# A graph-and-expert layer on one core: the store of a finished block moved into the next block, a small copy put ahead of a root, one subtraction cut in two

### What is the reference?

```python
w = softmax(feat @ Wr + br)                                   # router, one weight per node and expert
h = relu(bn(einsum('bfd,edh->bfeh', x, W1) + b1, ...))        # first layer
h = relu(bn(einsum('bfeh,ehk->bfek', h, W2) + b2, ...))       # second layer
y = einsum('bfeh,ehd->bfed', h, Wo) + bo                      # third layer
out = x + einsum('bfed,fe->bfd', y, w)
```

### What does the change do?

ScalarE no longer stores a block's result behind that block's last step. `store(fed - 1)` now stands at position 6 of the next block, behind the first `hidden`, the copy to `wt` and `root`; the register loads are taken out of it into `store_tiles`, at position 116 of the block before. The copy to `wt` is now `expert_weights`, at position 1, ahead of `root`. TensorE's `biases` goes from position 5 to 8 (ahead of the second half of `second`), VectorE's `o_begin` from half 2 to half 4. `hidden_low` becomes two subtractions of 128x512, each waiting for its own half of ScalarE's result, and `layer` waits for the low halves one by one. The closing loop has the same order: `hidden`, `expert_weights`, `store(fed - 1)`, `store_tiles`.

```diff
+            def store_tiles(fed):
+                for a in range(2):
+                    act.load(oregs[a * SUP:a * SUP + SIZES[fed]], order[0:1, a, AT[fed]:AT[fed] + SIZES[fed]])
             def store(fed):
                 for j in range(SIZES[fed]):
-                    act.load(oregs[0:1], order[0:1, 0, AT[fed] + j:AT[fed] + j + 1])
-                    act.load(oregs[1:2], order[0:1, 1, AT[fed] + j:AT[fed] + j + 1])
...
+            def expert_weights(fed):
+                act.wait_ge(sem("r_tp"), fed + 1)
+                act.copy(wt[:, 0:SIZES[fed] * P], bank(B_O, 0, SIZES[fed] * P)[0:EXPERTS, :]).then_inc(sem("r_wt"), 1)
...
-                        if step == 5:
-                            act.wait_ge(sem("r_tp"), fed + 1)
-                            act.copy(wt[:, 0:SIZES[fed] * P], bank(B_O, 0, SIZES[fed] * P)[0:EXPERTS, :]).then_inc(sem("r_wt"), 1)
+                        if step == 1:
+                            expert_weights(fed)
+                        if step == 6 and fed > 0:
+                            store(fed - 1)
+                        if step == EXP_AT * (EXPERTS - 1) + 4:
+                            store_tiles(fed)
...
             for fed in range(BLOCKS - 1):
                 block_its(fed + 1, fed, True)
-                store(fed)
             fed = BLOCKS - 1
             for e in range(EXPERTS):
                 hidden(fed, e, 0)
                 if e == 0:
-                    act.wait_ge(sem("r_tp"), fed + 1)
-                    act.copy(wt[:, 0:SIZES[fed] * P], bank(B_O, 0, SIZES[fed] * P)[0:EXPERTS, :]).then_inc(sem("r_wt"), 1)
+                    expert_weights(fed)
+                    store(fed - 1)
+                    store_tiles(fed)
                 hidden(fed, e, 1, B_STEP)
             store(fed)
...
             def hidden_low(fed, e):
-                dve.wait_ge(sem("f_h1"), LEAD + 2 * EXPERTS * fed + 2 * e + 2)
                 w = SIZES[fed] * P
-                tt(h1_low[:, :, 0:w], h1[:, :, 0:w], h1_high[:, :, 0:w].bitcast(F32), ALU.subtract).then_inc(sem("h_low"), 1)
+                for k in range(KH):
+                    dve.wait_ge(sem("f_h1"), LEAD + 2 * EXPERTS * fed + 2 * e + k + 1)
+                    tt(h1_low[:, k, 0:w], h1[:, k, 0:w], h1_high[:, k, 0:w].bitcast(F32), ALU.subtract
+                       ).then_inc(sem("h_low"), 1)
...
-                    if fed is not None and half == 2:
+                    if fed is not None and half == 4:
                         o_begin(fed)
...
-                pe.wait_ge(sem(low_name), low_count)
                 for h in range(KH):
+                    pe.wait_ge(sem(low_name), low_count[h])
                     last = part(w[:, 0, :, :], low, h, False, h == KH - 1)
...
-                        if at_step == 5:
+                        if at_step == 8:
                             biases(fed)
```

More of the change, by code:

```diff
@@ L1008, in rows_high @@
                 act.copy(x1t_high[:, :, 0:w], x1t[:, :, 0:w]).then_inc(sem("x_high"), 1)
-            oregs = [act.alloc_register(f"out{k}") for k in range(2)]
+            oregs = [act.alloc_register(f"out{k}") for k in range(2 * SUP)]
+            def store_tiles(fed):
+                for a in range(2):
+                    act.load(oregs[a * SUP:a * SUP + SIZES[fed]], order[0:1, a, AT[fed]:AT[fed] + SIZES[fed]])
             def store(fed):
                 for j in range(SIZES[fed]):
-                    act.load(oregs[0:1], order[0:1, 0, AT[fed] + j:AT[fed] + j + 1])
-                    act.load(oregs[1:2], order[0:1, 1, AT[fed] + j:AT[fed] + j + 1])
-                    tile = act.snap(oregs[0], min_val=0, max_val=TILES - 1)
-                    full = act.snap(oregs[1], min_val=0, max_val=TILES - 2)
+                    tile = act.snap(oregs[j], min_val=0, max_val=TILES - 1)
+                    full = act.snap(oregs[SUP + j], min_val=0, max_val=TILES - 2)
                     if j == 0:
@@ L2103, in first @@
                         pe.wait_ge(sem("f_h2"), LEAD + 2 * EXPERTS * fed + 2 * e)
-                layer(o, SIZES[fed], split_in[e % 2][:, 0, :, :, :], x1t_high, x1t_low, "x_low", LEAD + fed + 1
+                layer(o, SIZES[fed], split_in[e % 2][:, 0, :, :, :], x1t_high, x1t_low, "x_low", (LEAD + fed + 1,) * KH
                       ).then_inc(sem("f_l1"), 1)
@@ L2111, in second @@
                         pe.wait_ge(sem("f_h2"), LEAD + 2 * EXPERTS * fed + 2 * e)
-                layer(o, SIZES[fed], split_in[e % 2][:, 1, :, :, :], h1_high, h1_low, "h_low", LEAD + EXPERTS * fed + e + 1, b0
-                      ).then_inc(sem("f_l2"), 1)
+                layer(o, SIZES[fed], split_in[e % 2][:, 1, :, :, :], h1_high, h1_low, "h_low",
+                      [LEAD + KH * (EXPERTS * fed + e) + h + 1 for h in range(KH)], b0).then_inc(sem("f_l2"), 1)
             def o_part(j):
```

### What does the profiler show before the change?

How to read it: one execution, slowest core, us unless ns; L and a number is a source line. 1 busy time by engine, 2 the same in 40 slices (tenths; PEclk the granted TensorE clock), 3 DMA queues, 4 the chain that set the end, 5 groups by cost and what they waited for, 6 DMA issues and landing times.

```text
span 3484.0 us, 60155 instructions
## 1 busy us (share of the span) xinstructions
PE 2972.8 (85%) x17948; PEld 2623.2 (75%) x17948; DVE 2232.7 (64%) x5862; ACT 1000.4 (29%) x1702; POOL 2069.3 (59%) x2827
## 2 busy tenths in 40 slices
PE   0599996566779999999999999999898999989788
PEld 0477775556668878788888878888787887878677
DVE  4566666555567666767776677667676776766622
ACT  0433331001113323323333323333232332332244
POOL 1466666666566666666666666666666666666500
PEclk9999998677879999999999999999999999999999
DMA  7799997666669888787878888788787888877743
GB/s 178 247 291 303 297 293 231 204 193 208 200 218 284 257 252 257 250 266 254 270 249 258 259 254 271 243 267 254 249 269 243 273 253 252 255 248 252 230 130 130
DMA packets 638070, 852.74 MB, mean 245 GB/s; under 512 B 63579, under 2 KB 515497, under 8 KB 637607
## 3 DMA queue, kind: packets, MB, share of 16 engines
q1 hardware_dynamic: 495087, 536.50, 47.6%
q0 software_dynamic: 95776, 262.27, 25.8%
q10 hardware_dynamic: 46872, 50.02, 4.3%
HBM read 542.52 MB, written 314.58 MB: 246 GB/s over the span
## 4 chain that ended last, share of the span: by engine, by line
PE 56%; issue 15%; DVE 11%; DMA 5%; ACTq 4%; POOL 3%; another core or an unknown queue 3%; ACT 3%; DVEq 0%; POOLq 0%; PEld 0%; PEldq 0%
PE PS L1839 54%; DMA steps<-normed_nodes,steps 5%; DVE steps L1424 4%; POOL steps L798 3%; DVE h_low L1087 1%; DVE steps L1378 1%; DVE feed L1753 1%; PE PS L1909 1%; ACT feed L986 1%; ACT h_high L985 1%; ACTq L815 1%; ACTq L1014 1%; ACTq L1020 1%; DVE feed L1087 1%
## 5 line engine op out<-in xcount | busy, mean ns | idle before, releaser
L798 POOL DMA_INDIRECT steps<-normed_nodes,steps x1968 | 1950.4, 991 | 1112.8 <-issue 545.1
L1424 DVE SCALAR_TENSOR_TENSOR steps<-steps,PS 128x256 f32<-128x256 f32 x1968 | 942.9, 479 | 820.9 <-PE PS L1839 416.2
L1839 PE MATMUL PS<-steps 128*128 128x128 f32 x7872 | 1198.5, 290 | 247.6 <-issue 104.1
L1839 PEld LDWEIGHTS PS<-steps 128*128 128x128 f32 x7872 | 1105.7, 203 | 343.8 <-issue 249.0
L1839 PE MATMUL PS<-bases_s,feed 128*128 128x256 f32 x1568 | 369.8, 380 | 0.5 <-issue 0.5
L986 ACT ACTIVATE feed<-PS,bnc 128x512 f32<-128x512 f32 (+1 forms) x416 | 308.0, 752 | 163.6 <-PE PS L1839 140.5
L1378 DVE TENSOR_TENSOR steps<-steps 128x512 f32<-128x512 f32 x495 | 329.9, 687 | 4.3
L1839 PEld LDWEIGHTS PS<-bases_s,feed 128*128 128x128 f32 x1568 | 287.1, 190 | 35.5 <-issue 1.1
L985 ACT ACTIVATE h_high<-PS,bnc 128x512 fp32r<-128x512 f32 (+1 forms) x208 | 156.7, 753 | 532.6 <-PE PS L1839 315.2
L1839 PE MATMUL PS<-w_one,feed 128*128 128x256 f32 (+1 forms) x980 | 294.3, 433 | 2.2 <-issue 2.2
L1839 PE MATMUL PS<-h_high,split_in 128*128 128x512 f32 (+1 forms) x832 | 249.5, 424 | 9.8 <-ACT feed L986 9.8
(11 more groups left out here) (230 smaller groups left out, 2963.0 us busy)
## 6 DMA issues: line engine op xcount, KB each, us to landing
step_sums<-steps SPq DMA_DIRECT2D x492, 512.0 KB
split_in<-expert_split SPq DMA_DIRECT2D x104, 1024.0 KB
feed<-step_sums SPq DMA_DIRECT2D x392, 128.0 KB
steps<-step_types SPq DMA_DIRECT2D x126, 256.0 KB
steps<-normed_nodes,steps POOLq DMA_INDIRECT x1968
w_zero<-in_L_ffn_Wo_dram SPq DMA_DIRECT2D x52, 256.0 KB
w_one<-in_L_ffn_Wo_dram SPq DMA_DIRECT2D x52, 256.0 KB
mixbuf<-mix_hidden SPq DMA_DIRECT2D x50, 256.0 KB
```

The costliest lines, as they stand in the source:

```text
L798: pool.indirect_dma_start(out=ring[:, k, :], out_offset=None, in_=xnD, in_offset=bass.IndirectOffsetOnAxis(ap=idxc[:, u, k:k + 1], axis=0) ...
L1424: dve.scalar_tensor_tensor(acc[:, k % ACCR, :], acc[:, (k - 1) % ACCR, :], keepc[:, k:k + 1], PS[:, a:a + C], ALU.mult, ALU.add).then_inc( ...
L1839: return pe.matmul(o, a, b, start=start, stop=stop)
```

### What were the times without the change?

| | us |
|---|---|
| median of 3 runs | 3489.89 |
| the three runs | 3490.11, 3489.89, 3484.22 |
| the profiled execution, its own time | 3485.74 |
| its span in the trace | 3484.0 |
| TensorE busy | 2972.8 (85%) |
| VectorE busy | 2232.7 (64%) |
| POOL busy | 2069.3 (59%) |
| ScalarE busy | 1000.4 (29%) |

### What was predicted before the run?

POOL's own pace was taken to bound the kernel up to the last gather. Gains of 14.3 + 6.0 + 4.3 + 1.4 = 26.0 us gave 3459.7 us profiled, 3464 us as median, range 3454 to 3480.

### Did it help?

New time over old: 0.9939, so faster.

| | before | after |
|---|---|---|
| median of 5 runs, us | 3485.86 | 3471.38 |
| all runs, us | 3484.22 to 3490.11 | 3466.58 to 3473.11 |
| profiled execution, span, us | 3484.0 | 3471.2 |
| TensorE busy in the span | 2972.8 | 2978.8 |
| VectorE busy in the span | 2232.7 | 2236.0 |

The ratio of the times is 0.9939, with an interval of 0.9921 to 0.9958: 0.6% faster, some 21 us by the ratio. The forecast was 26 us, and the time lies inside the forecast range.

The account below looks back on a forecast made before the run.

Parts of the forecast that it names:

- POOL sets the end of the last gather: Stretch with gathers: POOL runs at its own 1.618 us a step, never waiting for TensorE, whose block-start stalls are covered.
- The halves: Two `hidden_low` subtractions in blocks with gathers: they hold gathers 12.3 us instead of 26.6, so POOL ends 14.3 us sooner.
- Behind the last gather: Block 12, closing loop and last store, where every stall counts: 11.7 us gained, range 8 to 13.
- block 12 up to `hidden`: First block after the last gather: `third` starts 7.4 us sooner, but the step-sum load limits the gain to 6.0 us.
- the closing loop: End of the kernel: `wt` ready at 3413.9 instead of 3418.25, a gain of 4.3 us; the halves give nothing there.
- the last store: Final store of the kernel: two tiles without their register loads, a gain of 1.4 us.
- The signs I named: Mean gather near 0.982 us, gaps unchanged, `wt` waits near nothing, gather waits up 20 to 30, last gather some 14 sooner.
- POOL's pace stays: Rival, stretch with gathers: halves catch as much as the whole, only 11.7 us remain, 3478 us; chance 0.15.
- TensorE's stalls count: Rival, blocks with gathers: 33.6 + 16.7 us come on top of 11.7, 3428 us; chance 0.05.
- The stores do land late: Rival at `o_begin`: stores take 6.5 us to land and POOL gains nothing, 8.3 us remain, 3482 us; chance 0.07.
- The slower case: Rival, stretch with gathers: every half may catch a gather, 34 us lost, 11.7 gained, 3512 us; chance 0.05.

Follow-up runs that it names:

- experiment 2: The changed kernel with the low part in one piece again, keeping the moves of store, `wt`, `biases` and `o_begin`: 3481.64 us, 0.9966 of the kernel before.
- experiments 3 and 4: The kernel before (3) and the changed kernel (4), each without POOL's clearing of line 796: 3656.34 us and 3579.97 us, 1.0475 and 1.0265 of the kernel before.
- experiment 6: The changed kernel with the full-precision first layer written back to PSUM, so `h_low` subtractions read one operand there: 3466.30 us, 0.9897 of the kernel before.
- first pair: The first profiled executions of the kernels before and after the change: spans 3484.0 and 3471.2 us.
- experiment 1: The kernel before with only the two halves of `hidden_low` and `layer`'s separate waits added: 3480.44 against 3491.86 us, 0.9971.
- second pair: Second profiled executions of the unaltered kernels before and after, taken later on one chip: spans 3501.4 and 3473.7 us.
- experiments 5 and 6: Changed kernel with low part in four, select product in two, `x1t_low` in four (5), or one `h_low` operand in PSUM (6): 0.9865 and 0.9897 of before.

### Why was the prediction right?

**POOL sets the end of the last gather.** Right, and shown: experiment 2 removed 33.6 us of TensorE's stalls and the middle piece did not shrink; experiments 3 and 4 showed those stalls count once POOL does not pace. In nine executions the middle piece is 2189.5 to 2191.5 us plus what the gathers lose. (The stretch behind the last gather, 185 us in the prediction, is 190.8 us; no sum used it.)

**The halves.** Forecast 14.3 us less caught by `h_low`; measured 14.8 and 12.9. Their own catch, forecast 12.3 us by the row of line 1378, is 11.8 to 14.7 us in four runs. That the cause is the second SBUF operand is shown by experiment 6, where one operand's place takes the price to nothing at the same length. The kernel before has the same contrast in it: the running sum of line 1424 reads one operand from PSUM; it is running at the point of 402 gathers, with 111 us of its work left in all, and these gathers lose nothing together (4 of them take over 1.00 us). It also bears on the rule of the Trainium skill (SBUF — State Buffer, "Who interferes with whom") that a VectorE instruction with two SBUF inputs contends with a GpSimd instruction that reads SBUF: these runs agree. The same section reports an older probe in which `tensor_tensor` did not stall DMAs, and infers that it leaves the writing of descriptors alone; here it does hold POOL's gathers (11.8 to 27.6 us in a run), and no run tells which part of a gather's issue is held.

**What I left out of that term.** POOL's gain was 8.7 and 13.1 us, since the select product caught 7.8 and 2.1 us more than before. It has as many instructions as before. Why it caught more is not shown: POOL's and VectorE's beats shift against each other, and other hits fall. Its catch runs from 24.2 to 34.9 us over the nine profiled executions in which it is uncut and POOL clears; the kernel before alone gives 24.6 and 27.3. I had priced the row that changes and held the other rows fixed; with this scatter the term needed some 5 us either way.

**Behind the last gather.** Forecast 11.7 us, 8 to 13, measured 15.0 and 17.3: more than the range allowed. In the first pair: block 12 up to `hidden` 5.2 us (forecast 6.0, bounded by the step sums as said); the rest of that block 1.9 us, which I had at nothing: an expert without gathers beside it takes 0.27 us less with halves (15.68 to 15.41 us from `first` to `first`, in experiment 1 too); the closing loop 6.3 us (forecast 4.3: 4.5 us of stall, and 1.9 us since TensorE's clock was at its half for less of the work behind it); the last store 1.6 us (forecast 1.4; 1.09 us for a tile against 1.93). In the second pair these four are 5.8, 2.0, 8.0 and 1.7 us; the closing loop gains more there, with TensorE's clock at 1.00 throughout after the change.

**Ahead of step 577.** The forecast had no term here, and 10.9 and 2.7 us came in. Part of it is there before any difference can be: the start of step 432 lies between 809.5 and 821.1 us over all thirteen profiled executions, in no order of the kernels. The rest, step 432 to step 577, is 230.4 to 232.0 us in the two profiles of before and in experiments 1 to 3, and 233.6 to 238.5 us in the eight profiles of kernels that have both parts. No added or moved instruction of the change lies in that stretch; VectorE's "remote" waits between 813 and 1060 us are 45.2 and 34.8 us in the two profiles of before, 62.3 and 55.6 us in the two of after (its rows of the running sum and of line 1087 or 1096). Why these waits are longer is not settled; it costs the changed kernel some 5 us.

**The sum.** The two terms forecast came to 23.7 and 30.4 us in the two pairs, 26.0 forecast. That this is so close is in part luck: POOL gained less than forecast and the tail more.

**The signs I named.** The mean gather came to 0.986 us (0.982 forecast), the gaps stayed, `wt` went to nothing, the last idle times fell as said. Three signs were wrong. POOL's last gather should have been some 14 us sooner; it was 2.2 us later in the first pair and 10.4 us sooner in the second, by what came in ahead of step 577. VectorE should not have idled for several us before `o_begin`; in block 12 it did, for 5.78 us (6.1 us in the second profile). And TensorE's waits for gathers should have risen by 20 to 30 us and rose by 4.1 (13.3 in the second pair). In the first pair the 47 us that `wt` and the low part set free went 11 us to waits put down to issue (35.4 to 46.5), 7 us to waits for the running sum (7.7 to 14.4), 4 us to gathers and 9 us to a shorter stretch; TensorE's busy time in it rose by 10 us. What becomes of covered time is not one row.

Of the rivals, that POOL's pace stays is ruled out by experiment 1 (the halves alone are faster, 0.9960 to 0.9982) and by experiments 5 and 6, in which fewer catches shorten the middle piece further; that TensorE's stalls count, by experiment 2. The stores do land late for `o_begin` (a wait of 5.78 us in block 12), but that costs less than the `wt` stall it replaces. The slower case asked for 0.22 us caught by each half; it is 0.07 to 0.08.

### What carries over to other kernels?

A stall counts only where no other engine sets the pace: look for an engine whose gaps are constant whoever is named as their releaser, and price an edit by what it does to that engine. Where GpSimd issues gathers beside VectorE, cut VectorE's instructions with two SBUF operands, or read one operand from PSUM, which left nothing caught here. It is not free: TensorE waited 50.2 us for the low part in experiment 6 (3.3 us after the change), which POOL's pace covered. Behind a pace there is only so much slack: a spare subtraction used it up here (31 us slower than the changed kernel). And a pace can be there for a reason: one clearing iteration left out in eight made the kernel some 16 us slower.

### What did the runs show of the hardware?

- A gather is held by what a two-operand SBUF instruction of VectorE that began ahead of it still has to run when the gather is 0.13 us old (half of the cases agree to 0.005 us). A second such instruction close behind does not hold it (1130.28: 0.37 us lost with 0.83 us of work left in the pair). With one operand in PSUM it is not held (60 gathers under `h_low` in experiment 6, 402 under the running sum in the kernel before).
- Which of the two began first decides. Of the select products and low parts that run at a gather's point in the kernel before, the 141 that began 0.05 us or more ahead of the gather all lengthen it; of the 57 that began after it, 52 cost it nothing. So the counts of hits include some that cost nothing.
- Without the clearing of line 796 the kernel is 4.75% slower, though POOL has less to do; the cause stays open.
- TensorE's granted clock was 0.50 for 7 us behind 5.88 us of idle time, in both profiles of before. In the same matmuls behind 1.40 us of it the clock was 1.00 in `biases`, and then 0.54 for 3.7 us in one profile and 1.00 in the other; that was worth 1.9 and 3.6 us on top of the stall.
